# More seven-product pieces in a graph layer with layer norm: 3, 7, 7, 6 by pair, a new order of the low parts, and row statistics on ScalarE

### Which function is being tuned?

```python
# x (4096, 256), adj (4096, 4096), weight (256, 256), t (1,), all float32
support = x @ weight
y = (1.0 - t) * support + t * (adj @ support)
out = layernorm(x + y)          # over the 256 features, eps 1e-5
```

### Which lines change?

Four things are changed at once.

1. Seven-product pieces. Pair 0 keeps 9, 11, 13. Pairs 1 and 2 take 3, 5, 6, 8, 9, 11, 13 where they had 3, 5, 7, 9, 11, 13; pair 3 takes 3, 5, 6, 8, 9, 11 where it had 3, 5, 7, 9, 11. The sums of x are formed for one piece more.
2. Order and halves. In VectorE's program the low part of piece k now stands ahead of the block sums of piece k+1. The low part of a seven-product piece is made in two halves, and TensorE takes the products of the first half (A11, A22) first.
3. Statistics of pairs 0 to 2. VectorE's eight bn_stats and the five small operations behind them go; ScalarE makes row sums (in place, at pieces 4 to 6) and sums of squares around the mean (pieces 7 to 9), in groups of 3, 3 and 2 row tiles, with one small VectorE operation behind each. The norm moves from pieces 7 and 8 to 11 and 12. Pair 3 keeps the old form.
4. Room. The sums of x and the weight lose buffers of their own: they lie in parts of z, the loads of z of pair 0 move from pieces 10 to 13 to pieces 12 to 15, and the weight is loaded a second time at the end for the last products.

```diff
-SEVEN = ((9, 11, 13), (3, 5, 7, 9, 11, 13), (3, 5, 7, 9, 11, 13), (3, 5, 7, 9, 11))
-FORMED = (5, 7, 9, 11, 13, 3)
+SEVEN = ((9, 11, 13), (3, 5, 6, 8, 9, 11, 13), (3, 5, 6, 8, 9, 11, 13), (3, 5, 6, 8, 9, 11))
+FORMED = (5, 6, 8, 9, 11, 13, 3)
-STATS_AT = 4
-VAR_AT = 5
-RSTD_AT = 6
-NORM_AT = 7
+ROW_SUMS_AT = 4
+MEAN_AT = 7
+SQUARES_AT = 7
+VAR_AT = 10
+ROOT_AT = 10
+RSTD_AT = 11
+NORM_AT = 11
+THIRDS = (range(0, 3), range(3, 6), range(6, 8))
-XT_AT = (10, 6, 6, 6)
-W_LOAD_AT = 11
+XT_AT = (12, 6, 6, 6)
+W_LOAD_AT = 10
+W_AT = 11
...
-        f_raw = sb("f_raw", [P, 4, P])
+        f_raw = z[:, BLOCKS - 1, :].rearrange("p (b f) -> p b f", b=4)
-        w_raw = sb("w_raw", [P, HALVES * C])
+        w_first = z[:, BLOCKS - 2, :]
+        w_again = adj_raw[:, ((PAIRS - 1) * PIECES + LAST) % RAW, 0, :]
...
+            def row_sums(q, rows):
+                for r in rows:
+                    act.wait_ge(sum_made, q * BLOCKS + r // 2 + 1)
+                    nc.scalar.activation(rows_x[:, r, :], rows_x[:, r, :], ACT.Copy,
+                                         accum_out=row_sum[:, r:r + 1]).then_inc(row_sums_made, 1)
+
+            def squares_around_mean(q, rows):
+                act.wait_ge(minus_mean_made, q + 1)
+                for r in rows:
+                    if q * ROW_TILES + r >= 2:
+                        act.wait_ge(row_squares_made, q * ROW_TILES + r - 1)
+                    nc.scalar.activation(squared[r % 2], rows_x[:, r, :], ACT.Square, bias=minus_mean[:, r:r + 1],
+                                         accum_out=row_squares[:, r:r + 1]).then_inc(row_squares_made, 1)
...
# low(q, k), VectorE
-                seven = k in SEVEN[q]
-                dve.wait_ge(hi_made, HI[q, k] - (1 if seven else 0))
-                nc.vector.tensor_tensor(adj_lo[:, s, :, :], adj_raw[:, n % RAW, :, :], adj_hi[:, s, :, :].bitcast(F32),
-                                        ALU.subtract).then_inc(lo_made, 1)
-                if seven:
+                if k not in SEVEN[q]:
+                    dve.wait_ge(hi_made, HI[q, k])
+                    nc.vector.tensor_tensor(adj_lo[:, s, :, :], adj_raw[:, n % RAW, :, :], adj_hi[:, s, :, :].bitcast(F32),
+                                            ALU.subtract).then_inc(lo_made, 1)
+                else:
+                    for i, blocks in enumerate((slice(A11, A22 + 1), slice(A21, A12 + 1))):
+                        dve.wait_ge(hi_made, HI[q, k] - 2 + i)
+                        nc.vector.tensor_tensor(adj_lo[:, s, blocks, :], adj_raw[:, n % RAW, blocks, :],
+                                                adj_hi[:, s, blocks, :].bitcast(F32), ALU.subtract).then_inc(lo_made, 1)
...
# VectorE's program, for each piece
+                    if q > 0 and k == MEAN_AT:
+                        mean(q - 1)
+                    if q > 0 and k == VAR_AT:
+                        variance_of_squares(q - 1)
+                    if q > 0 and k == RSTD_AT:
+                        scale_and_shift(q - 1, minus_mean, 1.0)
...
+                    if q < PAIRS - 1 or k <= LAST:
+                        low(q, k)
                     if k + 1 in SEVEN[q]:
                         form_sums(q, k + 1)
-                    if q < PAIRS - 1 or k <= LAST:
-                        low(q, k)
...
-                    if k == STATS_AT:
-                        statistics(q - 1)
-                    if k == VAR_AT:
-                        variance(q - 1, q - 1)
-                    if k == RSTD_AT:
-                        scale_and_shift(q - 1)
...
# seven(q, k), TensorE
+                pe.wait_ge(lo_made, LO[q, k] - 2)
+                three(joint(q)[:, 0, :], x_hi[:, k1, h1], x_lo[:, k1, h1], s, A11, ALL_ROWS, first, last)
+                if q == 0 or k == LATE:
+                    pe.wait_ge(f_lo_made, f + 1)
+                three(direct(q)[:, 2, :], f_hi[:, f, F4, :], f_lo[:, f, F4, :], s, A22, ALL_ROWS, False, False)
                 pe.wait_ge(lo_made, LO[q, k] - 1)
-                three(joint(q)[:, 0, :], x_hi[:, k1, h1], x_lo[:, k1, h1], s, A11, ALL_ROWS, first, last)
                 three(direct(q)[:, 0, :], x_hi[:, k2, h1], x_lo[:, k2, h1], s, A12, ALL_ROWS, False, False)
-                three(direct(q)[:, 1, :], x_hi[:, k2, h2], x_lo[:, k2, h2], s, A21, ALL_ROWS, False, False)
-                if q == 0 or (q == 1 and k == LATE):
-                    pe.wait_ge(f_lo_made, f + 1)
-                mm = three(direct(q)[:, 2, :], f_hi[:, f, F4, :], f_lo[:, f, F4, :], s, A22, ALL_ROWS, False, False)
+                mm = three(direct(q)[:, 1, :], x_hi[:, k2, h2], x_lo[:, k2, h2], s, A21, ALL_ROWS, False, False)
                 mm.then_inc(used, 1)
```

More of the change, by code:

```diff
@@ L71, in order @@
             if k in SEVEN[q]:
-                n_slot, n_hi, n_lo, n_sums = n_slot + 2, n_hi + 3, n_lo + 2, n_sums + 1
+                n_slot, n_hi, n_lo, n_sums = n_slot + 2, n_hi + 3, n_lo + 3, n_sums + 1
                 sums[q, k] = n_sums
@@ L130, in gnn_resnorm @@
         stats = sb("stats", [P, ROW_TILES, 6])
+        squared = [idle[:, i * C:(i + 1) * C] for i in range(2)]
         mean_sum = sb("mean_sum", [P, ROW_TILES])
@@ L134, in gnn_resnorm @@
         between = sb("between", [P, ROW_TILES])
+        row_sum, minus_mean, row_squares = between, mean_diff, squares
         var_eps = sb("var_eps", [P, ROW_TILES])
@@ L194, in gnn_resnorm @@
         var_made = sem("var_made")
+        row_sums_made = sem("row_sums_made")
+        minus_mean_made = sem("minus_mean_made")
+        row_squares_made = sem("row_squares_made")
         std_made = sem("std_made")
@@ L240, in load_rows, with load_weight @@
                 sp.dma_start(rows_x[:, r:r + 2, :], x_v[:, q * ROW_TILES + r:q * ROW_TILES + r + 2, :]).then_inc(rows_landed, 16)
+            def load_weight(place):
+                sp.dma_start(place.rearrange("p (h f) -> p h f", h=HALVES),
+                             weight.rearrange("(h p) f -> p h f", p=P)).then_inc(w_landed, 16)
             def load(q, k):
@@ L272, in _ @@
                                      .broadcast_to((P, 1))).then_inc(t_landed, 16)
-                        sp.dma_start(w_raw[:, :].rearrange("p (h f) -> p h f", h=HALVES),
-                                     weight.rearrange("(h p) f -> p h f", p=P)).then_inc(w_landed, 16)
+                        load_weight(w_first)
                     if q > 0 and k < 2:
@@ L284, in _ @@
                             sp.wait_ge(lo_made, LO[q - 1, "z"])
+                        if q == 0 and k == XT_AT[q] + BLOCKS - 2:
+                            sp.wait_ge(w_lo_made, 1)
+                        if q < 2 and k == XT_AT[q] + BLOCKS - 1:
+                            sp.wait_ge(f_lo_made, len(FORMED) - 1 + q)
                         sp.dma_start(z[:, k - XT_AT[q], :], xt[q, :, k - XT_AT[q], :]).then_inc(xt_landed, 16)
@@ L289, in _ @@
                 load_rows(PAIRS - 1, r)
+            sp.wait_ge(lo_made, LO[PAIRS - 1, LAST])
+            load_weight(w_again)
         @block.scalar
@@ L345, in f_high @@
                 act.wait_ge(f_made, f + 1)
-                nc.scalar.activation(f_hi[:, f, :, :], f_raw[:, :, :], ACT.Copy).then_inc(f_hi_made, 1)
+                nc.scalar.activation(f_hi[:, f, :, :], f_raw, ACT.Copy).then_inc(f_hi_made, 1)
             def z_high(q):
@@ L400, in _ @@
                         keep_p1(q)
-                    if k == XT_AT[q] + BLOCKS:
+                    if q == 0 and k == W_AT:
+                        act.wait_ge(w_landed, 16)
+                        nc.scalar.activation(w_hi[:, :], w_first, ACT.Copy).then_inc(w_hi_made, 1)
+                    if k == min(XT_AT[q] + BLOCKS, PIECES - 1):
                         scale_xt(q)
@@ L404, in _ @@
                         continue
-                    if q == 1 and k == 0:
-                        act.wait_ge(w_landed, 16)
-                        nc.scalar.activation(w_hi[:, :], w_raw[:, :], ACT.Copy).then_inc(w_hi_made, 1)
                     if k == Z_AT:
                         z_high(q - 1)
-                    if k == RSTD_AT:
+                    if ROW_SUMS_AT <= k < ROW_SUMS_AT + 3:
+                        row_sums(q - 1, THIRDS[k - ROW_SUMS_AT])
+                    if SQUARES_AT <= k < SQUARES_AT + 3:
+                        squares_around_mean(q - 1, THIRDS[k - SQUARES_AT])
+                    if k == ROOT_AT:
                         root(q - 1)
@@ L515, in x_forms @@
                     dve.wait_ge(rows_landed, ROW_TILES // 2 * 16)
+                    dve.wait_ge(lo_made, LO[0, "z"])
                 else:
@@ L539, in f_low @@
                 dve.wait_ge(f_hi_made, f + 1)
-                nc.vector.tensor_tensor(f_lo[:, f, :, :], f_raw[:, :, :], f_hi[:, f, :, :].bitcast(F32),
+                nc.vector.tensor_tensor(f_lo[:, f, :, :], f_raw, f_hi[:, f, :, :].bitcast(F32),
                                         ALU.subtract).then_inc(f_lo_made, 1)
@@ L604, in variance @@
             def variance(q, n, rows=slice(0, ROW_TILES)):
```

(30 more changed lines are left out.)

### What does the profiler show before the change?

One profiled execution on the slowest core, in us unless ns is written; L12 is line 12 of the kernel. 1 busy time (PEld: TensorE's weight loads), 2 busy tenths in 40 slices (PEclk: granted clock), 3 DMA queues, 4 the chain that ended last, 5 costly groups with the idle time before them and its releaser, 6 DMA issues.

```text
span 370.4 us, 4287 instructions
## 1 busy us (share of the span) xinstructions
PE 363.3 (98%) x1714; PEld 304.2 (82%) x1714; DVE 319.2 (86%) x361; ACT 203.6 (55%) x190; POOL 0.2 (0%) x4
## 2 busy tenths in 40 slices
PE   8999999999999999999999999999999999999993
PEld 5888888888898888888888888888889888888892
DVE  4788999989999996878999997885998998859586
ACT  5758647672736787544433597553263458654012
POOL 0000000000000000000000000000000000000000
PEclk9999999999999999999999999999999999999999
DMA  7998788577364694678534668559346458674002
GB/s 211 394 406 333 301 258 304 207 258 304 119 240 158 245 332 161 227 272 298 227 115 156 254 246 311 194 204 357 136 188 229 170 205 319 221 280 166 2 0 113
DMA packets 19811, 84.42 MB, mean 228 GB/s; under 512 B 2256, under 2 KB 3280, under 8 KB 11856
## 3 DMA queue, kind: packets, MB, share of 16 engines
q1 hardware_dynamic: 18640, 79.70, 59.7%
q10 hardware_dynamic: 1152, 4.46, 3.1%
HBM read 79.95 MB, written 4.19 MB: 227 GB/s over the span
## 4 chain that ended last, share of the span: by engine, by line
PE 98%; DVE 1%; issue 0%; DVEq 0%; ACT 0%; ACTq 0%
PE banks L765 86%; PE banks L850 5%; PE banks L814 4%; PE banks L910 1%; PE banks L760 1%; PE banks L798 1%; PE banks L891 0%; DVE rows_x L732 0%; DVE stats L602 0%; DVE rows_x L705 0%; DVE last_std L746 0%; DVEq L105 0%; ACT last_half_std L437 0%; DVE idle L637 0%; DVE last_moments L737 0%
## 5 line engine op out<-in xcount | busy, mean ns | idle before, releaser
L765 PE MATMUL banks<-adj_lo,x_hi 128*128 128x512 f32 (+1 forms) x400 | 153.1, 383 | 0.0
L765 PE MATMUL banks<-adj_hi,x_hi 128*128 128x512 f32 (+1 forms) x400 | 153.1, 383 | 0.0
L765 PE MATMUL banks<-adj_hi,x_lo 128*128 128x512 f32 (+1 forms) x400 | 153.1, 383 | 0.0
L504 DVE TENSOR_TENSOR adj_lo<-adj_raw,adj_hi 128x2048 fp32r<-128x2048 f32 x57 | 129.7, 2285 | 17.7 <-ACT adj_hi L325 13.8
L325 ACT ACTIVATE adj_hi<-adj_raw 128x2048 fp32r<-128x2048 f32 x39 | 74.4, 1914 | 40.0 <-PE banks L765 21.1
L765 PEld LDWEIGHTS banks<-adj_hi,x_hi 128*128 128x128 f32 x400 | 75.2, 188 | 14.7
L765 PEld LDWEIGHTS banks<-adj_hi,x_lo 128*128 128x128 f32 x400 | 75.2, 188 | 14.6
L765 PEld LDWEIGHTS banks<-adj_lo,x_hi 128*128 128x128 f32 x400 | 75.2, 188 | 14.5
L327 ACT ACTIVATE adj_hi<-adj_raw 128x1024 fp32r<-128x1024 f32 x20 | 21.2, 1060 | 35.3 <-PE banks L765 35.1
L333 ACT ACTIVATE adj_hi<-adj_sum 128x1536 fp32r<-128x1536 f32 x20 | 29.8, 1489 | 13.7 <-PE banks L765 13.7
L509 DVE TENSOR_TENSOR adj_lo<-adj_sum,adj_hi 128x1536 fp32r<-128x1536 f32 x20 | 35.0, 1751 | 1.2 <-ACT adj_hi L333 1.2
(11 more groups left out here) (96 smaller groups left out, 303.3 us busy)
## 6 DMA issues: line engine op xcount, KB each, us to landing
adj_raw<-adj_cols SPq DMA_DIRECT2D x59, 1024.0 KB, 4.9
rows_x<-x_rows SPq DMA_DIRECT2D x31, 256.0 KB, 6.0
z<-x_cols SPq DMA_DIRECT2D x16, 256.0 KB, 5.2
out<-rows_x ACTq DMA_DIRECT2D x3, 1024.0 KB, 4.3
adj_raw<-adj_cols SPq DMA_DIRECT2D x11, 256.0 KB, 6.7
adj_raw<-adj_cols SPq DMA_DIRECT2D x4, 512.0 KB, 8.6
out<-rows_x ACTq DMA_DIRECT2D x1, 768.0 KB, 3.3
adj_raw<-adj_cols SPq DMA_DIRECT2D x2, 128.0 KB, 3.6
```

The source lines that it names most:

```text
L504: nc.vector.tensor_tensor(adj_lo[:, s, :, :], adj_raw[:, n % RAW, :, :], adj_hi[:, s, :, :].bitcast(F32), ALU.subtract).then_inc(lo_made, 1)
L765: mm = nc.tensor.matmul(ps, wp, ap[:, s, b, cols], start=(first and i == 0), stop=(last and i == 2))
```

### How long did it take before?

| what | value |
| --- | --- |
| time, median of 3 | 372.1 us |
| profiled execution, its own time | 372.18 us |
| its span in the trace | 370.4 us |
| mean granted TensorE clock | 0.998 |
| TensorE busy | 363.3 us (98%) |
| VectorE busy | 319.2 us (86%) |
| ScalarE busy | 203.6 us (55%) |
| chain that ended last | TensorE 98%, of which the matmuls of the pieces 86% |
| VectorE waits for adj to land (before the sums of blocks) | 7.5 us in 7 waits, longest 3.1 us |
| normalize of a row tile on ScalarE, 128x256 | 587 ns, 28 of them |
| DMA, mean over the span | 228 GB/s; a 1 MB piece of adj lands 4.9 us after its issue |

### What was predicted before the run?

The prediction took TensorE to bound the kernel, with 98% of the chain of waits. From 372.1 us it took off 2.05 for nine matmuls and added 0.5 of stalls: 370.5 us, range 369.9 to 372.3.

### Did it help?

New time over old: 1.0059, so slower.

The changed kernel takes 374.5 us (median of 6, 374.20 to 374.69) against 372.1 us (median of 6, 371.90 to 372.38) for the kernel before: ratio 1.0059, 95% interval 1.0049 to 1.0069. It is 2.4 us slower, where 370.5 us was forecast.

What follows compares the result with a forecast made beforehand.

Steps and rivals of the forecast that it cites:

- Nine matmuls less are worth 2.05 us: On TensorE, three plain pieces become seven-product pieces: 9 matmuls fewer at 0.227 us each, 2.05 us off the path.
- VectorE's lead holds this mostly: VectorE's added work per pair would mostly be covered by its lead over TensorE, 2.3 us at piece 6.
- some 2 us: Net work VectorE gains per pair: 4.4 us and perhaps 0.6 added, 2.7 and a little over half a microsecond given back.
- other pieces led by 4 to 5: In the kernel before, VectorE's low parts at pieces other than 6 were ready 4 to 5 us before TensorE needed them.
- The tight places: Two seven-product pieces in a row, and plain pieces 10 and 12 behind ScalarE's work: leads from 0.5 us to a 0.7 us miss.
- so I allow 0.5 us of stalls over the three pairs: Allowance for TensorE stalls in pairs 1 to 3 together, 0.5 us added to the forecast time.
- The tail behind the last pieces stays as it is: The stretch after the last pieces was claimed unchanged, with no time added or saved.
- The strongest way to the other side: ScalarE's chain at pieces 9 to 12 misses TensorE by a further 1 us in each of three pairs: 373.5 us; slower 0.12.

### Why the prediction failed

Forecast: 370.5 us, faster. Measured: 374.5 us, slower than before by 2.4 us (ratio 1.0059, interval 1.0049 to 1.0069), outside the range and on the other side.

**The main cause.** In each of pairs 1 to 3, TensorE stalls about 1.1 us, nearly all of it at piece 12, and it stalls 1.0 us more at the last three pieces: 4.4 us, against 2.05 us saved. The change moved the normalizes of the previous pair from pieces 7 and 8 to 11 and 12, because statistics on ScalarE are ready later. There four of them (1.96 us) stand on ScalarE between the high parts of piece 11 and the high part of piece 12, in a chain that runs through both engines and has no lead left (no time between the end of a piece's low part on VectorE and the moment TensorE comes to that piece), as the extra seven-product pieces have used it. With the normalizes alone left out the kernel took 371.3 us, 3.25 us less; with the statistics made on VectorE in both kernels, the normalizes at pieces 11 and 12 made 376.1 us and at 7 and 8 made 372.5 us. Neither part does it alone: with the seven-product pieces of before and all else as changed the kernel took 372.2 us, and with the new ones but statistics and norm in their old places 372.5 us. The statistics on ScalarE have a smaller share: with them left out as well as the normalizes it took 370.2 us, 1.1 us less again.

**Nine matmuls less are worth 2.05 us.** Right. With the statistics and the normalizes of three pairs left out, the kernel took 370.2 us, and TensorE ran through pairs 1 to 3 without a stall.

**"VectorE's lead holds this mostly."** It holds in amount and not in time. VectorE is busy 82.3 of pair 1's 89.2 us, against 79.4 of 88.7 before, so it isn't full; and with 3 us of statistics given back to it and the normalizes back at pieces 7 and 8 the kernel became faster (372.5 us). The growth of 2.9 us is more than the "some 2 us" of the sum; the halved low parts are part of it, 0.16 us for each of seven pieces, 1.1 us and not 0.6. But in the changed kernel it waits 4.8 us of that pair for ScalarE's high parts of plain pieces. Seven-product pieces side by side make each engine wait for the other in turn (sums, high part, low part, next sums), and most of what ScalarE puts in between goes through: 1.1 us of squares ahead of the high part of piece 10 take 1.0 us of lead there (with and without statistics, normalizes left out in both), and 2.0 us of normalizes ahead of that of piece 12 take 1.5 us there. The leads that the prediction read off the kernel before were too good as well: "other pieces led by 4 to 5" us, but piece 8 of pair 1 led by 2.7, piece 12 by 1.0 and piece 10 by 0.5 us.

**The tight places.** Named rightly: "plain pieces 10 and 12, whose high parts stand behind squares and normalizes on ScalarE", with leads from 0.5 us down to a miss of 0.7 us. In the trace, the low part of piece 12 comes 0.75 us late.

**The step that failed** is the one after it: "so I allow 0.5 us of stalls over the three pairs". A miss of 0.7 us found in the schedule of a pair happens in each pair that has this schedule, so the estimate's own number gave 3 x 0.7 = 2.1 us, and the sum would have been about 372.2 us, no gain. Why only 0.5 us of it was kept, the prediction doesn't say; a lead at other pieces can't pay for a miss, as a stall that TensorE has had isn't got back. Measured: 1.1 us each, 3.4 us in all. In pair 1 that is 0.80 us of wait ahead of piece 12, 0.11 us that the first matmul after it adds, and 0.17 us at piece 10.

**"The tail behind the last pieces stays as it is."** A second step that failed, by 1.0 us; it was put at nothing without a reason. In the last pair the low part of piece 15 stands on VectorE behind the drain of the products, eight operations that add them up into z (342.74 to 348.02 us). Before, that part was ready at 343.8 us for a TensorE that came to it at 346.9; now it is ready at 349.25 for one that comes at 348.4. With the normalizes left out this stall stayed (0.93 us); with the statistics left out as well it fell to 0.07, and with statistics and norm both back in their old place to 0.37. So it is the general lateness of VectorE in the last pair, from either source, and not the normalizes as such. The traces show two ways to it: in the changed kernel the drain comes late behind a high part that had stood behind the normalizes; with these gone it comes late behind the load of piece 14, which starts only when the low parts of piece 11 are done. How much each weighs in the changed kernel was not parted.

**The strongest way to the other side** was this very one ("the chain through ScalarE at pieces 9 to 12 misses TensorE"), priced at 373.5 us with 0.12 for slower. The mechanism was right, its price 1 us short, about what the last pieces add, and its chance much too low.

**What stays open.** The new order and the halved low parts were not undone by themselves; that they cost nothing is shown only together with the rest, at the old seven-product pieces. No place for the normalizes was found that keeps the statistics on ScalarE and pays: one piece later gave 376.4 us, with the stall at piece 14 and late loads behind the store. With the statistics back on VectorE and 3, 7, 7, 6 pieces, 372.5 us is all that is reached, the saving being lost in stalls of 2.5 us, 1.3 of them in pair 1, where VectorE runs without a gap.

### What carries over to other kernels?

Where one engine sets the end and others feed it, ask for the lead of each single piece and not for busy shares: a miss at one place is paid in full, once per repetition of the schedule, whatever the lead is elsewhere. Work taken off a busy engine and given to a free one isn't free if the free one stands in the first one's chain: here 3 us a pair taken from VectorE came back as waits for ScalarE, and delayed the norm into the part of the pair where no lead was left. Put side work where the lead is largest (in the changed kernel pieces 2 to 8 led by 2.3 to 10 us, pieces 9 to 12 by 1.7 us down to a miss), though here even that only came out even (372.5 us against 372.1), and walk through the tail as its own stage.

### What did the runs show of the hardware?

A sum over a row on ScalarE comes as two instructions: an ACTIVATE of 128x256 of 400 ns (a plain copy) or 493 ns (the square with a bias per partition), and an ACTIVATION_READ_ACCUMULATOR of 187 ns. They overlap, so that a row tile costs 0.39 and 0.49 us from start to start; both sums for eight tiles take 7.1 us of ScalarE, where eight bn_stats take 2.7 us of VectorE (410 ns each). (The busy times of the four groups add up to 10 us a pair, which counts the overlap twice.) The Trainium skill, "ScalarE: Activation LUTs", section "What ACT_TABLE_LOAD costs", puts an ACTIVATE at 186 ns and 0.833 ns an element, with 93 ns more for each operand that points to a value per partition. By that, an estimate for 256 elements is 399, 492 and 585 ns with none, one and two such operands; the trace agrees with 400, 493 and 586 ns (copy, square, normalize).

The first matmul after a wait of TensorE takes 0.50 us instead of 0.39, and the second starts 0.34 us behind it where 0.227 is the rule, so a wait of 0.64 us, as the profile writes it, costs 0.9 us of the sequence. A low part that comes just in time isn't free either: piece 10, whose low part ended 0.04 us before TensorE was due, shows no wait and still cost 0.15 to 0.17 us in each pair.
